# Separate orders for the first and last batches, small vectors turned by TensorE, weight tiles placed one by one

### Which function is being tuned?

```python
def reference(x, ctx_1024, g_xattn, g_ffn, Wq, Wkv, Wout, gm, bm, gl, bl, w1, conv_w, conv_b, w2):
    # attention: B=32, S=256, D=512, 8 heads of 64
    xn = layernorm(ctx_1024, gm, bm)
    ln = layernorm(_layernorm(x), gl, bl)
    q = ln @ Wq
    k, v = jnp.split(jnp.concatenate([xn, ln], axis=-2) @ Wkv, 2, axis=-1)
    q, k, v = (heads(q), heads(k), heads(v))
    attn = jax.nn.softmax(einsum('bhid,bhjd->bhij', q / scale, k))
    x = x + jnp.tanh(g_xattn[0]) * (merge_heads(attn @ v) @ Wout)
    # feed-forward: hidden 2048; bit_linear rounds x to 8 bits per token and w to -1, 0, 1 by mean(|w|)
    h = bit_linear(_layernorm(x), w1)
    h = silu(depthwise_conv1d(h, conv_w, conv_b))          # three taps along the tokens
    return x + jnp.tanh(g_ffn[0]) * bit_linear(h, w2)
```

### What was edited?

- Each engine has three written-out orders: `opening()` for what comes before iteration 5, `step(t)` for iterations 5 to 31, and `closing()` for the rest. `step` keeps the order that each engine had. The PSUM bank of a use is its place in the whole written-out order, modulo five.
- SyncE issues ctx and x of batch 0 first, then the small vectors, then Wkv, ctx of batch 1, Wq and Wout. ScalarE issues the load of w2 later.
- The small vectors are loaded as rows into `probs`, TensorE turns them into a score tile, and VectorE copies them out.
- The 32 weight tiles are 32 uses of the bank order, with other work between them, on TensorE and VectorE.
- `out_stored` is two semaphores, one for each half of the tokens. `first_residual` stands between other transfers of the opening.

```diff
-        USES = [
-            ("q", 0, 1, sig.q_lo, 2, 1), ("ctxT", 0, 0, sig.zT_ready, 8, 2), ("ctxT", 1, 0, sig.zT_ready, 8, 4),
...
+        ORDER = OPENING_USES + [(t - lag, use, part) for t in range(STEADY, B) for lag, use, part in STEADY_USES] + CLOSING_USES
+        NTH = {use: n for n, use in enumerate(ORDER) if use[1] != "pad"}
+
+        def bank(b, use, part):
+            return gen[:, NTH[b, use, part] % GEN, :]
...
             def constants():
-                with nc.allow_non_contiguous_dma(reason="small vectors, once"):
-                    for i, vec in enumerate((gm, bm, gl, bl)):
-                        sp.dma_start(affine[:, i, :], vec.rearrange("(c p) -> p c", p=P)).then_inc(sig.consts_loaded, 16)
-                    sp.dma_start(cw[:, :, :], conv_w.rearrange("(c p) a k -> p c (a k)", p=P)).then_inc(sig.consts_loaded, 16)
-                    sp.dma_start(cb[:, :], conv_b.rearrange("(c p) -> p c", p=P)).then_inc(sig.consts_loaded, 16)
-                    for i, g in enumerate((g_xattn, g_ffn)):
-                        sp.dma_start(gates[:, i:i + 1], g.rearrange("(o n) -> o n", o=1).broadcast_to([P, 1])).then_inc(sig.consts_loaded, 16)
+                for i, vec in enumerate((gm, bm, gl, bl)):
+                    sp.dma_start(crows[0:DT, i * P:(i + 1) * P], vec.rearrange("(c p) -> c p", p=P)).then_inc(sig.consts_loaded, 16)
+                sp.dma_start(crows[0:CT, 4 * P:5 * P], conv_b.rearrange("(c p) -> c p", p=P)).then_inc(sig.consts_loaded, 16)
+                sp.dma_start(crows[0:CT, 5 * P:8 * P], conv_w.rearrange("(c p) a k -> c (p a k)", p=P)).then_inc(sig.consts_loaded, 16)
+                for i, g in enumerate((g_xattn, g_ffn)):
+                    sp.dma_start(crows[0:1, 8 * P + i:8 * P + i + 1], g.rearrange("(o n) -> o n", o=1)).then_inc(sig.consts_loaded, 16)
...
# SyncE
+            def opening():
+                load_ctx(0); load_x(0); constants(); load_projection(0); load_ctx(1); load_projection(1); load_projection(2)
+                load_x(1); load_ctx(2); transpose_hi(0, 0); transpose_lo(0, 0); transpose_hi(0, 1); load_x(2)
...
# TensorE
+            def small_vectors():
+                pe.wait_ge(sig.consts_loaded, 8 * 16)
+                ps = sim_ps[:, 0, 0, :]
+                for i in range(4):
+                    nc.tensor.transpose(ps[:, i * DT:(i + 1) * DT], crows[0:DT, i * P:(i + 1) * P], identf[0:DT, 0:DT])
...
+                nc.tensor.matmul(ps[:, 5 * CT:5 * CT + 2], ones[0:1, :], crows[0:1, 8 * P:8 * P + 2], start=True, stop=True) \
+                    .then_inc(sig.consts_psum, 1)
...
+            def weight_transpose(n):
+
+                if free := bank_free(0, "wT", n):
+                    pe.wait_ge(*free)
+                pe.wait_ge(sig.w_rounded, 2 if n < CT else 4)
...
+            def opening():
+                small_vectors(); ctxT(0, 0); ctxT(0, 1); xT(0, 0); xT(0, 1); v(0, 0); v(0, 1); q(0, 0); ctxT(1, 0); k(0, 0)
+                ctxT(1, 1); k(0, 1); sim(0, 0); mean(0); k(0, 2); sim(0, 1); v(0, 2); k(0, 3); xT(1, 0); sim(0, 2); q(0, 1)
...
+                sim(0, 7); weight_transpose(1); q(1, 1); weight_transpose(2); ctxT(2, 1); sim(1, 0); weight_transpose(3)
+                v(1, 3); weight_transpose(4); sim(1, 1); weight_transpose(5); weight_transpose(6); weight_transpose(7)
...
+            def closing():
...
+                wo(31, 0); wo(31, 1); amax(30); second_scales(30); first_units(31); f1(31, 0); f1(31, 1); f1(31, 2)
+                f1(31, 3); f1(31, 4); f2(30, 0, 0); f2(30, 0, 1); f1(31, 5); f1(31, 6); f1(31, 7); f2(30, 0, 2)
+                f2(30, 0, 3); f2(30, 1, 0); f2(30, 1, 1); f2(30, 1, 2); f2(30, 1, 3); amax(31); second_scales(31)
+                f2(31, 0, 0); f2(31, 0, 1); f2(31, 0, 2); f2(31, 0, 3); f2(31, 1, 0); f2(31, 1, 1); f2(31, 1, 2)
+                f2(31, 1, 3)
+
+            pe.wait_ge(sig.const_ready, 1)
+            opening()
+            for t in range(STEADY, B):
+                step(t, t % 2)
+            closing()
...
# ScalarE
+            def opening():
+                ctx_norm(0); kv_affine(0, 0); kv_affine(0, 1); kv_hi(0, 0); kv_hi(0, 1); projection_hi(0); x_norm(0)
+                load_w1b(); projection_hi(1); kv_affine(0, 2); projection_hi(2); load_w2(); kv_hi(0, 2); kv_affine(0, 3)
+                v_hi_(0, 0, 0); kv_hi(0, 3); ctx_norm(1); load_w1a(); magnitudes(0); v_hi_(0, 1, 0); q_hi_(0, 0); x_norm(1)
+                kv_affine(1, 0); k_hi_(0, 0); kv_affine(1, 1); magnitudes(1); exp(0, 0); k_hi_(0, 1); sums_scale(0, 0)
+                magnitudes(2); k_hi_(0, 2); probs_hi(0, 0); exp(0, 1); k_hi_(0, 3); v_hi_(0, 2, 0); kv_hi(1, 0)
...
# VectorE
             def constants():
-                dve.wait_ge(sig.consts_loaded, 8 * 16)
-                nc.vector.tensor_scalar(affine[:, :, :], affine[:, :, :], X_SC, None, ALU.mult).then_inc(sig.affine_ready, 1)
+                dve.wait_ge(sig.consts_psum, 1)
+                ps = sim_ps[:, 0, 0, :]
+                nc.vector.tensor_scalar(affine[:, :, :].rearrange("p i c -> p (i c)"), ps[:, 0:4 * DT], X_SC, None, ALU.mult).then_inc(sig.affine_ready, 1)
+                nc.vector.tensor_copy(cb[:, :], ps[:, 4 * DT:4 * DT + CT]).then_inc(sig.consts_copied, 1)
...
+            def weight_tile(n):
+                if n == 0:
+                    dve.wait_ge(sig.wabs_ready, 4)
+                dve.wait_ge(sig.wT_psum, n + 1)
+                nc.vector.tensor_scalar(wT[:, n * 4 * P:(n + 1) * 4 * P], bank(0, "wT", n), 1.0, -1.0, ALU.min, ALU.max).then_inc(sig.wT_ready, 1)
...
+            def opening():
+                ctx_moments(0); x_moments(0); constants(); ctx_moments(1); projection_lo(0); projection_lo(1)
+                projection_lo(2); v_lo_(0, 0, 0); x_moments(1); v_lo_(0, 1, 0); q_lo_(0, 0); k_lo_(0, 0); scores_max(0, 0)
```

More of the change, by code:

```diff
@@ L156, in build @@
             consts_loaded = sem("consts_loaded")
+            consts_psum = sem("consts_psum")
+            consts_copied = sem("consts_copied")
             const_memset = sem("const_memset")
@@ L284, in build @@
[L284 to L292, removed]
-        def bank_free(b, use, part):
[L296 to L307, removed]
-                n -= GEN
@@ new lines, in build @@
+        OPENING_USES = [
[19 rows of a table added]
+        ]
+        STEADY_USES = [
[5 rows of a table added]
+        ]
+        CLOSING_USES = [
[7 rows of a table added]
+        ]
+        ORDER = OPENING_USES + [(t - lag, use, part) for t in range(STEADY, B) for lag, use, part in STEADY_USES] + CLOSING_USES
+        NTH = {use: n for n, use in enumerate(ORDER) if use[1] != "pad"}
+        def bank(b, use, part):
+            return gen[:, NTH[b, use, part] % GEN, :]
+        def bank_free(b, use, part):
+            n = NTH[b, use, part] - GEN
+            while n >= 0 and ORDER[n][1] == "pad":
+                n -= GEN
+            if n < 0:
+                return None
+            b, use, part = ORDER[n]
+            reader, per_batch, count = READERS[use, part]
+            return reader, per_batch * b + count
@@ L411, in store @@
             def store(b, j, k):
-                if j == 0 and due(b):
-                    sp.wait_ge(sig.out_stored, 16 * TT * b)
+                if due(b):
+                    sp.wait_ge(sig.out_stored[j], 16 * b)
                     sp.sem_inc(sig.passed, 1)
@@ new lines, in weight_transpose @@
+            def weight_transpose(n):
+                if free := bank_free(0, "wT", n):
+                    pe.wait_ge(*free)
+                pe.wait_ge(sig.w_rounded, 2 if n < CT else 4)
+                for c in range(4):
+                    if n < CT:
+                        half, a = w1s[n % 4 // 2], n // 4
+                        src = half[:, n % 2 * 4 + c, a * P:(a + 1) * P]
+                    else:
+                        src = w2s[:, c, (n - CT) * P:(n - CT + 1) * P]
+                    mm = nc.tensor.transpose(bank(0, "wT", n)[:, c * P:(c + 1) * P], src, identf[:, :])
+                mm.then_inc(sig.wT_psum, 1)
@@ L512, in sim @@
             def sim(b, s):
                 pair, qt = s // TT, s % TT
+                if at(b, 0) and s == 0:
+                    pe.wait_ge(sig.affine_ready, 1)
+                    pe.wait_ge(sig.consts_copied, 3)
                 pe.wait_ge(sig.k_lo, DT * b + pair + 1)
@@ L566, in k @@
                 c = slice(j * P, (j + 1) * P)
-                split(bank("k", j), [(wkv_h[:, d, c], wkv_l[:, d, c], kvT_h[:, d, :], kvT_l[:, d, :]) for d in range(DT)]) \
+                split(bank(b, "k", j), [(wkv_h[:, d, c], wkv_l[:, d, c], kvT_h[:, d, :], kvT_l[:, d, :]) for d in range(DT)]) \
                     .then_inc(sig.k_psum, 1)
@@ L577, in q @@
                     c = slice((2 * part + i) * P, (2 * part + i + 1) * P)
-                    mm = split(bank("q", part)[:, i * S:(i + 1) * S],
+                    mm = split(bank(b, "q", part)[:, i * S:(i + 1) * S],
```

(102 more changed lines are left out.)

728 lines of the change are left out of this document (214 added, 514 removed), and 31 rows, old and new, of tables (CLOSING_USES, OPENING_USES, STEADY_USES).

### Where does the old version spend its time?

How to read it: one execution, slowest core, us unless ns; L and a number is a source line. 1 busy time by engine, 2 the same in 40 slices (tenths; PEclk the granted TensorE clock), 3 DMA queues, 4 the chain that set the end, 5 groups by cost and what they waited for, 6 DMA issues and landing times. The chain is left out here.

```text
span 2109.7 us, 42478 instructions
## 1 busy us (share of the span) xinstructions
PE 1976.9 (94%) x13834; PEld 1116.6 (53%) x13896; DVE 1967.1 (93%) x3603; ACT 1757.1 (83%) x3498; POOL 972.2 (46%) x1000
## 2 busy tenths in 40 slices
PE   0989999999999999999999999999999999999865
PEld 0455555555555555555555555555555555555432
DVE  2598999999999999999999999999999999999987
ACT  2957998988998889889998988998889889998741
POOL 2322544455445445554544455445445554544343
PEclk9999999999999999999999999999999999999977
DMA  6336555565656455556455564655555556554530
GB/s 229 95 66 128 98 104 105 103 121 101 121 108 111 100 107 110 111 114 121 101 106 103 103 121 101 124 114 105 98 112 107 114 107 121 103 107 83 100 65 20
DMA packets 621752, 225.13 MB, mean 107 GB/s; under 512 B 584672, under 2 KB 584672, under 8 KB 621024
## 3 DMA queue, kind: packets, MB, share of 16 engines
q1 hardware_dynamic: 618928, 214.04, 52.1%
q10 hardware_dynamic: 2608, 8.39, 1.1%
HBM read 62.96 MB, written 16.78 MB: 38 GB/s over the span
## 5 line engine op out<-in xcount | busy, mean ns | idle before, releaser
L789 ACT ACTIVATE probs<-sim_ps,nmax 128x512 f32<-128x512 f32 x512 | 349.0, 691 | 150.3 <-DVE nmax L1110 115.4
L1463 POOL TENSOR_TENSOR p_split<-probs,p_split 128x1024 f16<-128x1024 f32 x96 | 212.8, 2217 | 357.7 <-ACT p_split L813 319.9
L1450 POOL TENSOR_TENSOR late<-late,sc 128x1024 f32<-128x1024 f32 x128 | 321.1, 2530 | 101.2 <-ACT sc L881 101.2
L1110 DVE TENSOR_REDUCE nmax<-sim_ps 128x2 f32<-128x1024 f32 x256 | 310.8, 1214 | 17.9 <-PE sim_ps L521 15.4
L635 PE MATMUL gen<-xqT,wT 128*128 128x256 bf16 x2048 | 264.7, 276 | 12.8 <-DVE late L1220 8.4
L1433 POOL TENSOR_SCALAR late<-late,cw,cb 128x256 f32<-128x256 f32 x256 | 155.1, 614 | 231.9 <-issue 216.7
L644 PE MATMUL gen<-wT,late 128*128 128x512 bf16 x962 | 243.0, 385 | 11.3 <-DVE late L1180 7.7
L635 PEld LDWEIGHTS gen<-xqT,wT 128*128 128x128 bf16 x2048 | 191.9, 99 | 94.9 <-issue 54.6
L1125 DVE SCALAR_TENSOR_TENSOR p_split<-probs,rinv,p_split 128x512 f16<-128x512 f32 x320 | 224.2, 740 | 5.4 <-ACT p_split L801 5.1
L801 ACT ACTIVATE p_split<-probs,rinv 128x512 f16<-128x512 f32 x320 | 212.2, 714 | 6.3 <-DVE rinv L1117 6.3
L472 PE MATMUL gen<-wkv_h,kvT_h 128*128 128x512 f16 x512 | 195.9, 383 | 2.3 <-DVE wT L1080 2.3
(11 more groups left out here) (135 smaller groups left out, 5057.2 us busy)
## 6 DMA issues: line engine op xcount, KB each, us to landing
cin<-in_ctx SPq DMA_DIRECT2D x32, 512.0 KB, 4.5
xin<-in_x SPq DMA_DIRECT2D x32, 512.0 KB, 4.3
late<-in_x SPq DMA_DIRECT2D x32, 512.0 KB, 4.4
out<-late SPq DMA_DIRECT2D x64, 256.0 KB, 2.1
pT<-p_split SPq DMA_TRANSPOSE x512, 3.3
late<-in_L_ffn_w ACTq DMA_DIRECT2D x1, 4096.0 KB, 18.0
wT<-in_L_xattn_Wkv SPq DMA_DIRECT2D x1, 2048.0 KB, 16.3
late<-in_L_ffn_w ACTq DMA_DIRECT2D x1, 2048.0 KB, 10.6
```

The costliest lines, as they stand in the source:

```text
L789: nc.scalar.activation(probs[:, s % 2, h, :], sim_ps[:, s % SIMS, h, :], ACT.Exp, bias=nmax[:, s % 2, h:h + 1], scale=1.0, accum_out=psums ...
L1110: nc.vector.tensor_reduce(nmax[:, s % 2, :], sim_ps[:, s % SIMS, :, :], AX.X, ALU.max, negate=True).then_inc(sig.max_ready, 1)
L1450: nc.gpsimd.tensor_tensor(silus(i), silus(i), rows(), ALU.mult) \
L1463: nc.gpsimd.tensor_tensor(p_split[:, s % 2, 1, :], probs[:, s % 2, :, :].rearrange("p h n -> p (h n)"), p_split[:, s % 2, 0, :], ALU.subtr ...
```

### How long did it take before?

| | before |
|---|---|
| median of 3 runs | 2110.54 us (2107.98 to 2111.94) |
| profiled execution, its own time | 2111.52 us |
| its span in the trace | 2109.7 us |
| TensorE busy | 1976.9 us (94%) |
| VectorE busy | 1967.1 us (93%) |
| ScalarE busy | 1757.1 us (83%) |
| GpSimd busy | 972.2 us (46%) |
| ctx or x of a batch, issue to landing | 4.5 us, 4.3 us |
| Wkv (2048 KB), issue to landing | 16.3 us |

### What was expected?

At full flow VectorE and TensorE together were taken as the bound, so only idle time at the two ends could go: 30 + 8 + 6 = 44 us, from 2110.5 to about 2066 us, range 2048 to 2086.

### What happened to the run time?

Change in run time: -1.5%.

The kernel after took 2079.65 us (2076.20 to 2080.35), against 2110.54 before: ratio 0.9851, 95% interval 0.9828 to 0.9874. It is faster by 30.9 us (1.5%); the interval allows 27 to 36 us. Its profiled execution took 2076.20 us, with a span of 2074.4. It is the fastest of the three, so differences between two traces come out larger than those of the medians: the two spans differ by 35.3 us.

The account below looks back on a forecast made before the run.

Parts of the forecast that it names:

- the start: Opening: ctx and x first and vectors as rows put the first low half of v near 31 us; about 30 us gained.
- the packing: Behind the first v: packing the first batches gives back some 8 of VectorE's 26.2 idle us.
- the closing: End of the kernel: mixing the last batch with batch 30 may return 6 us of VectorE idle time.
- the placing of the weight tiles: Opening: 32 tiles among other work free ScalarE and TensorE, but VectorE does the same tiles; nothing more counted.
- The rival: Early start given back in the opening, and another bank phase adds 2 us to each of 27 steps: about 2120 us; slower 0.04.
- ctx and x held up by eight small-vector loads: Opening: TensorE does nothing before 43 us, since ctx and x queue behind eight small-vector loads; no separate size.

### Why the time fell inside the forecast's range: three terms of the sum too large, and one left at nothing

The forecast was 2066 us, 44 us faster; measured were 2079.65, 30.9 us faster, in the upper half of the range 2048 to 2086. The direction and the place were right: the gain is idle time taken out of the first 175 us, and the steps in the middle did not change. The size was in range partly by luck. The terms for the start, the packing and the closing were too large, and the placing of the weight tiles, put at nothing, gained.

The main cause comes in two large parts. With ctx and x issued and normalised first and the small vectors as rows, and all else as before, the old kernel takes 2092.2 us and gains 18.1. Placing the 32 weight tiles singly gains 8.3 us against the new kernel with the tiles in one stretch at the place of the tenth, which takes 2087.9. All the rest of the change is the step between those two kernels. It brings 4.3 us, which isn't clear of the noise, since their runs overlap. This rest holds the new order of the opening, w2 issued later, another place of the stretch and the new closing, and was not taken apart. By this path the parts are 18.1 + 4.3 + 8.3 = 30.7 us. They are not independent: the order of the first loads (Wkv and Wout ahead of ctx and x, or behind them) is worth 10.6 us in the old order of work, the difference of 18.1 and 7.5, and 3.9 in the new one.

**The first low half of v near 31 us, and 30 us gained by it.** The instant was right: 30.33 us against 61.91 before. The way to it was in part luck. Wkv was expected to go out at 7 us and to need 8 to 16; it went out at 4.59 and needed 7.75. The low half of Wkv was ready at 21.75 us, and 8.6 us of matmuls and of other work on ScalarE followed, for which the forecast had no term. The worth of that instant is the step that failed. With the whole new opening but the tiles in one stretch, at the place of the last one, the first v is also 31.9 us earlier, and the kernel takes 2093.2 us, only 17.1 less than the old one. A lead at the first v was taken for a lead at the end. The trace of the new kernel shows where the lead goes. VectorE takes a maximum over each block of scores, and the first of them came 34.0 us earlier than before, the third 19.9 and the eleventh 16.4. Between the first and the third lie 22.3 us, against 8.2 before, because three passes of ScalarE over the feed-forward weights, 3.62 us each, stand there among the attention work, while in the old kernel all four passes come before the first maximum. One of the three also waits 3.81 us for its weights, whose load took 15.0 us to land.

**Another 8 us from packing the first batches.** The rest of the change, packing included, brought 4.3 us with the tiles in one stretch at the place of the tenth, and nothing with the stretch at the place of the last (2093.2 against 2092.2 us for the early start alone). So about half of this term is seen at most, and it hangs on where the stretch lies.

**Nothing more from placing the weight tiles singly, since VectorE clamps the same 32 tiles.** This is the step that was wrong in kind. The clamping takes the same busy time, but where it lies decides whether it is idle time filled or time added. In the kernel before, these windows stand ahead of the stretch, over it and behind it:

```profile
110.00:142.00 32.00, 26.54 (x218) 15.69 (x217) 29.76 (x41) 27.63 (x64) 8.57 (x8) 0.99 0.41 79
142.00:163.00 21.00, 18.63 (x128) 14.92 (x128) 19.93 (x38) 0.30 (x1) 4.01 (x7) 0.91 0.07 10
163.00:185.00 22.00, 22.00 (x119) 9.84 (x118) 13.88 (x23) 13.96 (x29) 4.27 (x5) 0.94 0.68 148
```

The columns are the stretch, its length, busy us of TensorE, its weight loads, VectorE, ScalarE and GpSimd, the granted clock, DMA share and GB/s. During the stretch VectorE is full (19.93 of 21 us) and looks like the bound, so I counted no gain. But each engine keeps its fixed order, so the next maximum of the scores waits until the clamps are done, and with it the exponential. These are two maxima that follow one another in VectorE's order, and the exponential behind the second, in the kernel before:

```profile
133.59 1.21 DVE L1110 TENSOR_REDUCE nmax<-sim_ps 128x2 f32<-128x1024 f32 x1
...
162.83 1.23 DVE L1110 TENSOR_REDUCE nmax<-sim_ps 128x2 f32<-128x1024 f32 x1
...
164.09 0.69 ACT L789 ACTIVATE probs<-sim_ps,nmax 128x512 f32<-128x512 f32 x1 [21.79 <-DVE nmax L1110]
```

and the same two maxima in the kernel after, with five of the tiles between them:

```profile
117.17 1.21 DVE L1053 TENSOR_REDUCE nmax<-sim_ps 128x2 f32<-128x1024 f32 x1
118.29 3.07 DVE L1020 TENSOR_SCALAR wT<-gen 128x512 bf16<-128x512 f32 x5
...
122.87 1.19 DVE L1053 TENSOR_REDUCE nmax<-sim_ps 128x2 f32<-128x1024 f32 x1
```

The second maximum comes 29.2 us after the first with the stretch between them, and 5.7 us with five tiles: here the lead rises from 16.4 to 40.0 us. With the stretch put back at the place of the last tile, the maximum ahead of it has a lead of 39.7 us and the one behind it 22.5. In the kernel before, ScalarE works 0.30 of 21 us during the stretch, and behind it VectorE itself is idle 8.1 of 22 us. The cost of a stretch lies on the engine beside it and in the time behind it. Where the tiles are spread, from 96 to 134 us, VectorE is busy 37.17 of 38 us and ScalarE 28.00; with the tiles moved behind, 23.89 and 30.09. The single stretch costs 13.6 us at the place of the last tile and 8.3 us at the place of the tenth. So 8.3 us are the spreading, as far as one place for the stretch can tell, and 5.3 go with the place.

**6 us from the closing.** With the old closing put back into the new kernel it took 2077.1 us, no slower than the new one. The forecast read 9.5 and 9.8 us of VectorE idle at the end as room. They are waits within the last batch: from the first channel maximum of batch 31 to the last output took 26.6 us before (2079.89 to 2106.53) and 25.2 after (2045.96 to 2071.14), and what differs is the last 24 matmuls, 8.3 against 6.9 us, at granted clocks of 0.66 and 0.76 of full speed. That difference isn't the order's: with the old closing these matmuls took 8.3 us in one kernel and 6.8 in another. The step failed because there was no second batch left to mix in where the idle time lies.

**The rival, that another phase of the five banks slows each of 27 steps.** It did not happen: the lead over the old kernel stays between 34.5 and 35.5 us from batch 3 to batch 28. Its price was also added wrongly. About 2120 us is the forecast of 2066 plus 27 steps of 2 us; with the early start given back as well, as the rival says, the sum would be about 2150.

**ctx and x held up by eight small-vector loads.** This was right but small by itself: as rows, with the loads in their old order, they gain 7.5 us in the old kernel, because ctx, issued at 4.58 us behind and beside the weights, still arrives only at 24 us. With ctx and x issued first as well the gain is 18.1. In the new kernel the old order of the loads costs 3.9 us; there the first v comes 6.0 us later, and a pass of ScalarE waits 2.3 us less for its weights.

The Trainium skill, page "DMA: Bandwidth & Descriptors", section "Rules for kernel authors", says that a strided last dimension is split into one descriptor per element. The trace agrees: the first 45 us of the old kernel show 6640 packets under 512 bytes, the first 45 us of the new one 221.

### What carries over to other kernels?

One-time work that fills an engine from end to end can still be worth rearranging: look at what the engines beside it do meanwhile and at the idle time right behind it. Spread such work over the waits of a latency-bound stage, one piece at each wait; here 20.2 us of clamping went into a window in which VectorE, without it, was over a third idle. When a first batch is brought forward, follow the lead from mark to mark until the steady part begins, and look at what its order sets among the first units (here three passes over the feed-forward weights). Idle time at the very end counted as room only where other work was left at that moment, and here none was.

### What did the runs show of the hardware that was not expected?

- A load of 2 KB in its per-partition form held the issuing queue for 11.09 us while 6 MB of weight loads were under way, and the eight vector loads together held it from 1.2 to 28.1 us; as rows each took 0.25 to 0.42 us to issue. One such line of the timeline, of the kernel before and of the kernel after:

```profile
2.31 11.09 SPq L349 DMA_DIRECT2D affine<-in_L_xattn_gl  x1
```

```profile
2.48 0.29 SPq L385 DMA_DIRECT2D probs<-in_L_xattn_gl  x1
```

- The per-partition form isn't the only thing that held the queue. With the vectors as rows and w2 under way, a contiguous weight load of 1024 KB held it for 7.22 us in the old kernel with the early start (Wout) and for 7.35 us in the old kernel with the rows alone (Wq). The same two took 0.51 and 0.47 us to issue in the kernel after.

- Loads slow one another strongly: Wkv (2048 KB) took 16.3 us to land with the 4096 KB of w2 issued at the same instant, and 7.8 us when w2 was issued later. Issued first of all in both cases and with the vectors as rows, it took 16.4 us beside w2 and 7.9 without. The DMA engines' mean busy share in the first 45 us rose from 0.77 to 0.92, and the bytes moved from 257 to 338 GB/s.
- The granted clock of TensorE in the window from 96 to 134 us was 1.00 with the tiles between other work and 0.87 without them; TensorE was busy 36.79 and 28.87 us there. So the stage in which TensorE had more gaps ran part of the time at the lower of its two levels, 1.2 GHz.
